# Attention in pairs of heads with mask and denominators on TensorE, and batch 0 routed during batch 1

## The diff under test

Heads go in 16 pairs. Each head's queries and keys lie in a group of 32 rows, where an even and an odd copy of the keys (two for each of two groups, four in all) zero the other head's 16 rows; the scores of a pair use two such row groups and two banks. A bfloat16 identity times a bfloat16 mask is added to the diagonal blocks by TensorE; VectorE only takes minima. The exponentials read the scores from PSUM, write to SBUF and sum nothing; the probabilities are turned back into the bank of the scores. The denominators come from matmuls with ones beside the values, and the values are divided after them, so GpSimd does nothing per head. Values of two heads share a group of 32 rows, so the projection has two contractions instead of four. ScalarE uses logarithm and exponential instead of a square root, and loads the Tanh table first of all. `residual`, `moments`, `normalise`, logits, choice and counts of batch 0 are placed in iterations 12 to 17 of the loop; `rank_experts`, `mark_experts` and `mark_places` are split by batch. Weights of the chosen eight come from the exponentials of the eight alone. Eight experts instead of six get their slots one at a time. The expert loop is otherwise the same.

```diff
-SCORES = 4
+SCORE_BANKS = 6
+EXPS = 4
 PROBS = 8
 ROWS = GATHERED * TOPK
 RANKS = TILES * TOPK
-SINGLES = 6
+SINGLES = 8
...
+            def scores(i):
+                heads = (2 * i, 2 * i + 1)
+                if 2 * i >= SCORE_BANKS:
+                    pe.wait_ge(probT_act, i - SCORE_BANKS // 2 + 1)
+                    pe.wait_ge(probT_dve, i - SCORE_BANKS // 2 + 1)
+                for qt, cols in enumerate((slice(0, P), slice(P, 3 * P))):
+                    for n in heads:
+                        b, g, y, j = head_of(n)
+                        rows = slice(HP * j, HP * j + HP)
+                        at = b * S
+                        nc.tensor.matmul(bank[n % SCORE_BANKS][:, cols], qT[rows, g, at + qt * P:at + qt * P + P],
+                                         kT[rows, y, g, at:at + qt * P + P], start=(qt == 0), stop=False,
+                                         skip_group_check=True)
+                for n in heads:
+                    for c in (0, 2):
+                        last = nc.tensor.matmul(bank[n % SCORE_BANKS][:, c * P:c * P + P], identb[:], maskb[:],
+                                                start=False, stop=True, skip_group_check=True)
+                    last.then_inc(scored, 1)
...
+            def values(quad):
+                pe.wait_ge(probT_act, 2 * quad + 2)
+                pe.wait_ge(probT_dve, 2 * quad + 2)
+                b, _, y, _ = head_of(4 * quad)
+                if y == 0 and quad:
+                    pe.wait_ge(attT_done, quad // 2)
+                for kt, first in ((0, 0), (1, P)):
+                    for den in (0, 1):
+                        for j in range(4):
+                            n = 4 * quad + j
+                            g = head_of(n)[1]
+                            weights = ones_of[:, y, :] if den else v_sb[:, QT * b + kt, 8 * g + 2 * j + y, :]
+                            last = nc.tensor.matmul(bank[6][HP * j:HP * j + HP, den * S + first:den * S + S], weights,
+                                                    probT[n % PROBS][:, kt * 2 * P:2 * P + kt * P],
+                                                    start=(y == 0 and kt == 0 and den == 0),
+                                                    stop=(y == 1 and kt == 1), skip_group_check=True)
+                last.then_inc(pv_done, 1)
...
+            queries(0)
+            pe.wait_ge(q_dve, 1)
+            pe.wait_ge(k_act, 1)
+            pe.wait_ge(consts, n_consts[0])
+            for i in range(PAIRS + 3):
+                if i < PAIRS:
+                    if i == 1:
+                        pe.wait_ge(k_act, GROUPS)
+                        pe.wait_ge(k_dve, GROUPS)
+                    if i == 2:
+                        pe.wait_ge(q_act, 1)
                     scores(i)
+                if i == 0:
+                    values_in()
+                    queries(1)
+                if i == 3:
+                    pe.wait_ge(v_dve, 2)
+                    pe.wait_ge(router_in, 16)
+                    turn_blocks([(router_sb[:, k * P:k * P + P], bank[6][:, k * E:k * E + E]) for k in range(KC)],
+                                router_turned)
+                    pe.wait_ge(v_act, 2)
+                    pe.wait_ge(wout_in, 16)
+                    turn_blocks([(wout_sb[:, o, g * P:g * P + P], bank[7][:, (g * KC + o) * P:(g * KC + o + 1) * P])
+                                 for g in range(GROUPS) for o in range(KC)], wout_turned)
+                if 0 <= i - 2 < PAIRS:
+                    turn_probs(2 * i - 4)
+                    turn_probs(2 * i - 3)
+                if i == 4:
+                    pe.wait_ge(rT_done, 1)
+                    pe.wait_ge(v_zeroed, 1)
+                if i >= 4 and i % 2 == 0:
+                    values(i // 2 - 2)
+                if i == 11:
+                    pe.wait_ge(woT_done, 1)
                     project(0)
+                if i == 14:
+                    turn_xn2(0)
+                if i == 15:
+                    logits(0)
+                if i == 17:
+                    pe.wait_ge(logits_exped, QT)
+                    count(0)
...
+            def keys(y):
+                nc.scalar.activation(kT[:, y, 0, :], bank[2][:], ACT.Copy, scale=parity[:, y:y + 1]).then_inc(k_act, 1)
...
+            def exps(n):
+                act.wait_ge(lows_done, n // 2 + 1)
+                if n >= EXPS:
+                    act.wait_ge(probs_turned, n - EXPS + 1)
+                scored_in, out_to = bank[n % SCORE_BANKS], prob[n % EXPS]
+                nc.scalar.activation(out_to[:, 0:P], scored_in[:, 0:P], ACT.Exp, bias=lows[:, n, 0:1], scale=-1.0)
+                nc.scalar.activation(out_to[:, P:3 * P], scored_in[:, P:3 * P], ACT.Exp, bias=low1[:, n:n + 1],
+                                     scale=-1.0).then_inc(exped, 1)
+
+            def keep_probs(n):
+                act.wait_ge(probs_turned, n + 1)
+                if n >= PROBS:
+                    act.wait_ge(pv_done, (n - PROBS) // 4 + 1)
+                copy(probT[n % PROBS], bank[n % SCORE_BANKS][:, 0:3 * P]).then_inc(probT_act, 1)
...
+            for i in range(PAIRS + 3):
+                if i < PAIRS:
+                    exps(2 * i)
+                    exps(2 * i + 1)
+                if i == 0:
+                    act.wait_ge(v_mm, 2)
+                    act.wait_ge(v_zeroed, 1)
+                    v_in = bank[7][:].rearrange("p (t h d) -> p t h d", t=QT, d=HD)
+                    for y in range(2):
+                        copy(v_sb[:, QT:2 * QT, y::2, y * HD:y * HD + HD], v_in[:, :, y::2, :]).then_inc(v_act, 1)
+                if i == 1:
+                    act.wait_ge(q_mm, 2)
+                    copy(qT[:, 1, :], bank[5][:]).then_inc(q_act, 1)
+                if i == 3:
+                    act.wait_ge(router_turned, 1)
+                    copy(rT[:].rearrange("p k n -> p (k n)"), bank[6][:, 0:KC * E]).then_inc(rT_done, 1)
+                    act.wait_ge(wout_turned, 1)
+                    copy(woT.rearrange("p g n -> p (g n)"), bank[7][:]).then_inc(woT_done, 1)
+                if 0 <= i - 2 < PAIRS:
+                    keep_probs(2 * i - 4)
+                if i == 12:
+                    spread(1, slice(0, QT))
+                if i == 14:
+                    keep_xn2T(0)
+                if i == 16:
+                    exp_logits(0)
...
+            def find_lows(i):
+                for n in (2 * i, 2 * i + 1):
+                    dve.wait_ge(scored, n + 1)
+                    last = v.tensor_reduce(lows[:, n, :], bank[n % SCORE_BANKS][:, 0:3 * P].rearrange("p (c k) -> p c k", c=3),
+                                           AX.X, ALU.min)
+                then(last)
+                v.tensor_tensor(low1[:, 2 * i:2 * i + 2], lows[:, 2 * i:2 * i + 2, 1], lows[:, 2 * i:2 * i + 2, 2],
+                                ALU.min).then_inc(lows_done, 1)
+
+            def keep_probs(n):
+                dve.wait_ge(probs_turned, n + 1)
+                if n >= PROBS:
+                    dve.wait_ge(pv_done, (n - PROBS) // 4 + 1)
+                v.tensor_copy(probT[n % PROBS], bank[n % SCORE_BANKS][:, 0:3 * P]).then_inc(probT_dve, 1)
+
+            def keep_values(group):
+                dve.wait_ge(pv_done, 2 * group + 2)
+                if group >= GROUPS:
+                    dve.wait_ge(projected, 1)
+                then(v.reciprocal(rden, bank[6][:, S:2 * S]))
+                v.tensor_tensor(attT[:, group % GROUPS, :], bank[6][:, 0:S], rden, ALU.mult).then_inc(attT_done, 1)
...
+            for i in range(PAIRS + 3):
+                if i < PAIRS:
+                    find_lows(i)
+                if i == 0:
+                    dve.wait_ge(v_mm, 1)
+                    dve.wait_ge(v_zeroed, 1)
+                    v_in = bank[6][:].rearrange("p (t h d) -> p t h d", t=QT, d=HD)
+                    for y in range(2):
+                        v.tensor_copy(v_sb[:, 0:QT, y::2, y * HD:y * HD + HD], v_in[:, :, y::2, :]).then_inc(v_dve, 1)
+                if 0 <= i - 2 < PAIRS:
+                    keep_probs(2 * i - 3)
+                if i >= 6 and i % 4 == 2:
+                    keep_values(i // 4 - 1)
+                if i == 12:
+                    residual(0)
+                    moments(range(QT))
+                if i == 13:
+                    normalise(1, range(QT), xn2_done)
+                if i == 16:
+                    choose(0)
+                if i == 17:
+                    weigh(0)
+                    place(0)
+            rank_experts(0)
+            residual(1)
+            moments(range(QT, TILES))
+            normalise(2, range(QT, TILES), xn2_done)
+            mark_experts(0)
+            mark_places(0)
+            choose(1)
+            mark_places(1)
+            weigh(1)
+            place(1)
...
-            for n in range(HEADS):
-                pool.wait_ge(inverted, n + 1)
-                for qt, cols in enumerate((slice(0, P), slice(P, 3 * P))):
```

(129 more changed lines are left out.)

494 lines of the change are left out of this document (177 added, 317 removed).

## What the kernel has to compute

```python
# B, S, H, NH, L = 2, 256, 256, 16, 64; HD = 16
qp = q @ Wq.T
k, v = split(latent_kv @ Wkv_expand.T, 2)
scores = einsum('bhqd,bhkd->bhqk', qh, kh) / sqrt(HD)
scores = where(causal, scores, finfo.min)
out = einsum('bhqk,bhkd->bhqd', softmax(scores), vh) ; return out @ Wout.T
...
# experts: E, I, TOP_K, CAPACITY = 64, 96, 8, 128
probs = softmax(x @ router_weight.T)
topw, topi = top_k(probs, 8); topw /= sum(topw)
# pos: the token's place in its expert's queue, in token order; places past 128 are dropped
h = silu(g) * u                      # g, u = split(xe @ gate_up_proj)
y = sum over the 8 of (h @ down_proj) * topw
...
x = x + tanh(g_xattn) * xattn(layernorm(x), ctx, ...)
x = x + tanh(g_ffn) * ffn(layernorm(x), ...)
```

## Baseline

| what | before |
|---|---|
| median of the runs | 254.25 us |
| the profiled execution: time, span | 252.79 us, 251.1 us |
| TensorE matmul busy | 208.8 us (83%) |
| VectorE, ScalarE, GpSimd busy | 158.3, 130.0, 114.6 us |
| first scores start | 24.78 us |
| last projection ends (residual starts) | 77.95 us |
| chain in the attention, one head: L461 turn, L451, L453 scores | 0.33 + 0.22 + 0.43 us |
| chain in the attention, values of four heads (L480, L484) | 0.57 + 0.22 us |
| granted TensorE clock 0 to 80 us; 80 to 90; 90 to 100; 100 to 130 | 1.00; 0.58; 0.50; 0.84 to 0.87 |

### Profiler output for the unedited kernel

One profiled execution on the slowest core, in us unless ns is written; L12 is line 12 of the kernel. 1 busy time (PEld: TensorE's weight loads), 2 busy tenths in 40 slices (PEclk: granted clock), 3 DMA queues, 4 the chain that ended last, 5 costly groups with the idle time before them and its releaser, 6 DMA issues.

```text
span 251.1 us, 4952 instructions
## 1 busy us (share of the span) xinstructions
PE 208.8 (83%) x1412; PEld 178.3 (71%) x1412; DVE 158.3 (63%) x572; ACT 130.0 (52%) x437; POOL 114.6 (46%) x170
## 2 busy tenths in 40 slices
PE   1978899998975613584999999999999999998970
PEld 1555776777643612473799999999999999997860
DVE  2691677629725296692467757766766767648783
ACT  2474999946961400532366566566566556453410
POOL 3600466624630007106455455455455455467760
PEclk9999999999999555879799999999999999999998
DMA  6999999995000203246799995554554554333433
GB/s 169 251 239 249 238 238 246 240 245 121 0 4 0 86 21 91 67 121 207 184 293 352 331 373 191 158 168 150 156 168 150 156 171 127 81 84 97 103 90 99
DMA packets 38302, 40.89 MB, mean 163 GB/s; under 512 B 4674, under 2 KB 35716, under 8 KB 38276
## 3 DMA queue, kind: packets, MB, share of 16 engines
q1 hardware_dynamic: 34436, 27.99, 42.7%
q0 software_dynamic: 3840, 12.59, 16.9%
HBM read 32.83 MB, written 7.74 MB: 162 GB/s over the span
## 4 chain that ended last, share of the span: by engine, by line
PE 60%; issue 10%; POOL 9%; ACT 7%; DVE 7%; DMA 5%; POOLq 1%; SPq 0%; DVEq 0%; ACTq 0%
PE bank L565 14%; PE bank L576 10%; PE bank L586 9%; POOL gate_w L385 6%; PE bank L555 5%; PE bank L453 3%; PE bank L395 3%; ACT work L648 3%; PE bank L461 3%; PE bank L492 3%; PE bank L592 2%; DMA xn<-xn_dram,slot_token 2%; PE bank L451 2%; ACT gate_w L625 2%; POOL xe L374 2%
## 5 line engine op out<-in xcount | busy, mean ns | idle before, releaser
L374 POOL DMA_INDIRECT gate_w<-xn_dram,slot_token x56 | 56.6, 1010 | 49.3 <-PE bank L565 47.4
L565 PE MATMUL bank<-gate_w,work 128*128 128x192 f32 x256 | 54.0, 335 | 0.0
L576 PE MATMUL bank<-y_high,scatter 128*128 128x256 f32 x156 | 48.1, 334 | 1.3 <-DVE y_low L923 1.2
L693 ACT ACTIVATE work<-bank,gate_w 128x256 f32<-128x256 f32 x56 | 26.6, 475 | 43.3 <-PE bank L586 41.6
L921 DVE CAST y_high<-work 128x256 fp32r<-128x256 f32 x64 | 25.6, 400 | 30.0 <-ACT work L693 30.0
L565 PEld LDWEIGHTS bank<-gate_w,work 128*128 128x128 f32 x256 | 41.7, 197 | 0.1
L357 POOL TENSOR_SCALAR work<-work,rrec 128x128 f32<-128x128 f32 x64 | 26.5, 429 | 32.3 <-DVE rrec L780 31.9
L576 PE MATMUL bank<-y_low,scatter 128*128 128x256 f32 x156 | 39.8, 282 | 0.0
L586 PE MATMUL bank<-down_all,work 96*128 96x256 f32 x128 | 39.4, 389 | 0.0
L648 ACT ACTIVATE work<-work,rmin 128x128 f32<-128x128 f32 x64 | 28.5, 448 | 8.5 <-DVE rmin L749 8.4
L680 ACT COPY work<-bank 128x256 f32<-128x256 f32 x64 | 24.0, 375 | 16.9 <-PE bank L555 16.9
(11 more groups left out here) (156 smaller groups left out, 333.7 us busy)
## 6 DMA issues: line engine op xcount, KB each, us to landing
gate_w<-_L_ffn_gate_up_proj_dram SPq DMA_DIRECT2D x16, 768.0 KB, 12.0
ye_dram<-work SPq DMA_DIRECT2D x50, 128.0 KB
down_all<-in_L_ffn_down_proj_dram SPq DMA_DIRECT2D x16, 384.0 KB, 10.6
gate_w<-xn_dram,slot_token POOLq DMA_INDIRECT x56, 3.6
x_sb<-in_x_dram SPq DMA_DIRECT2D x1, 512.0 KB, 3.9
xn_dram<-xn SPq DMA_DIRECT2D x4, 128.0 KB, 1.9
out_dram<-xn SPq DMA_DIRECT2D x4, 128.0 KB, 1.8
work<-in_L_xattn_Wq_dram SPq DMA_DIRECT2D x1, 256.0 KB, 3.7
```

The costliest lines, as they stand in the source:

```text
L374: pool.indirect_dma_start(out=rows, out_offset=None, in_=xn2_dram, in_offset=bass.IndirectOffsetOnAxis(ap=slot_token[:, e:e + 1], axis=0), ...
L565: last = nc.tensor.matmul(bank[3 + e % 2][:, 0:2 * I], xeT[e % 2][:, c, :], gate_w[:, e, c * 2 * I:(c + 1) * 2 * I], start=(c == 0), stop= ...
L576: last = nc.tensor.matmul(bank[6 + t // 2][:, t % 2 * H:t % 2 * H + H], scatter[e % 2][:, t * P:t * P + P], (y_high, y_low)[part][e % 2][: ...
L693: nc.scalar.activation(y_sb[e % Y_RING], y_bank(e)[:, 0:H], ACT.Copy, scale=weight_of(e)).then_inc(y_done, 1)
```

## Expected

It took setup steps, then TensorE in attention, short VectorE steps in routing and TensorE again as bounds; setup -10, attention +18, routing and expert start -11.5 gave near -3.5 us: 250 us, range 240 to 262.

## Timing with the edit

Run time went up by 10.1%.

The changed kernel is slower: 280.45 us (median of 10 runs, 276.83 to 284.27) against 253.39 us for the kernel before in the same comparison (251.81 to 254.89). The ratio is 1.1015, 95% interval 1.0957 to 1.1072, some 26 us.

What follows compares the result with a forecast made beforehand.

Steps and rivals of the forecast that it cites:

- The loop was read off the diff: Attention: next scores wait for ScalarE's probability copy, behind exponentials that need the previous pair's scores; priced at +18 us.
- Its size, 3.8 us a pair: Attention loop period: scores and mask 0.8, minima and join 1.25, exponentials 1.2, copy 0.46, hand-overs 0.1; against 2.6 before.
- The full clock: Attention: the 3.8 us period, summed without any fall of TensorE's granted clock.
- the sentence on the other side: Attention: slower if idle TensorE's clock falls or two heads' scores do not overlap; 0.7 us a period, 260 us; slower 0.39.
- Setup, 10 us gained: Before attention: fewer key copies, no Tanh load in the path, later turning; first scores at about 15 us, not 25.
- Attention in all, 72 us: First scores at 15 us to last residual's end at about 87: thirteen 3.8 us periods from about 26, then a tail.
- Routing and start of the experts, 11.5 us gained: After attention: 3.5 us less to first slot number, 3 less to all, 4 to 5 more hidden by eight single experts.
- the tail: Attention's end, after the thirteen periods up to the last residual's end: some 9 us.

## Review

### Why the kernel got slower, and where the prediction failed

The prediction was 250 us, faster, and the kernel takes 280.45 us (ratio 1.1015, 1.0957 to 1.1072). The direction was wrong. The loop that makes the kernel slower was seen, but it was priced at full clock and too short, and the setup was credited with 8.3 us that it did not gain.

**Main cause.** The change ties TensorE, VectorE and ScalarE into one serial loop per pair of heads. ScalarE copies the turned probabilities of pair i-2 only after the exponentials of pair i; those need the minima of pair i's scores; and the scores of pair i+1 need that copy, because they reuse its bank. So each pair pays scores and mask 1.18 us, minima and join with hand-over about 1.5, exponentials about 1.1 and the copy 0.4, one behind the other: 4.21 us at full clock. The kernel before spent 0.98 us a head on scores and turning, back to back on TensorE. Moving that one copy before the exponentials, with every instruction kept, brought the kernel from 280.45 to 261.39 us and the ratio to the kernel before from 1.1015 to 1.0192, some 21 of the 26 us.

**The clock made the loop dearer.** TensorE, which was busy 47.7 of 52 us in the old attention, was busy 66.7 of 91 us in the new one, part of that at half speed. Its granted clock was 0.79 on average there, where the old attention had 1.00. Six of the twelve periods from pair 3 to pair 15 took 5.3 to 6.8 us instead of 4.2, 11.2 us more together. Five of the six, with 10.1 us of this, began with their score matmuls at half clock (1.65 instead of 0.92 us), after TensorE had waited 1.6 to 3.3 us for ScalarE's copy; two of the five also hold work that comes once, 1.45 us of turning weights and 0.66 of turning tokens. In the sixth VectorE's inversion of 1.76 us stood before the minima, because slow value matmuls had pushed it there; in a period at full clock the same inversion added 0.15 us.

When TensorE was given 1.3 us of useless matmuls in every second pair, the clock stayed at 1.00 from pair 5 on and the last ten periods took 43.9 instead of 49.0 us. The total stayed at 279.41 us: the start of the attention took 5.9 us more in that kernel's profile, before any of the useless matmuls, and these lengthened its end. The Trainium skill says in "TensorE: Matmul & The Clock Gate", section "What's actually happening", that the default state is throttled and activity releases the throttle, and in "HAM oscillation — how this bites in real kernels" that a kernel whose matmuls wait for a DMA between short bursts can start each burst throttled again. The alternation of 0.92 and 1.65 us for the same score matmuls, here behind waits for ScalarE, agrees with it. How long a wait it takes is not shown: behind waits of 2.29 us the scores ran once in 0.92 us and twice in 1.65. So the waits of the loop keep the low clock coming back; it held at 1.00 over the ten periods once they were filled, and also once the copy was moved. It is no main cause of its own: at full clock the loop still takes 4.2 us a pair (4.4 with the useless matmuls in it), against 3.5 with the copy moved.

**The denominators on TensorE are not the main cause.** They doubled the value matmuls. With them left out, the attention behind the scores of pair 4, where the first of them would stand, took 66.8 us against 69.7, since TensorE mostly waits longer, at a granted clock of 0.69 instead of 0.79 over ten periods. That kernel took 288.69 us all the same; 4.5 us of it were lost before pair 4 and 8.6 behind the attention, for a reason that stays open. With the copy moved the work counts for more: there, a pair with values fills TensorE for 3.28 us without a gap, where two heads took 1.96 us of scores and turning plus 0.4 of values before (four heads' values: 0.57 + 0.22 us).

**The steps of the prediction, one by one.** It forecast 3.5 us less, and the two profiles differ by 24.1 us more.

- *The loop was read off the diff*: right. Its mechanism, scores, minima, exponentials, copy, next scores, is the chain that the profile shows. The prediction priced it, as 18 us more in the attention, and took it for less than the gains elsewhere.
- *Its size, 3.8 us a pair*: too small. At full clock it is 4.21. The scores and the mask took 1.18 us and not 0.8: two heads took 0.92 us of scores in two row groups, where one head alone took 0.65. Minima, join and hand-over took 1.5 and not 1.35. Over twelve periods the 0.41 us are 5 us.
- *The full clock*: this was the step that failed most. It stood in the sentence on the other side, as 0.7 us a period and 260 us, and was left out of the sum. The score matmuls alone lose 0.73 us at half clock, the values and denominators another 1.28, and the five periods that began at half clock lost 10.1 us, the work that comes once included. Together with the size this makes the twelve periods 14.4 us longer than predicted.
- *Setup, 10 us gained*: the step that failed next, by 8.3 us; 1.7 were gained. The copies and the table load left the path as forecast, but TensorE started at 8.9 instead of 5.4 us since weights and context landed later, key matmuls (3.71 us) and the queries of the first group (3.77 us) remained in series, and both ran at about 1.1 us per 128x512 record, where the queries of before took 0.59. Holding back the stream of expert weights did not change this beyond chance (first scores at 22.35 us, against 22.38 to 23.08 in kernels that did not); what delays the inputs stays open.
- *Attention in all, 72 us*: it took 90.3. Beside the 14.4 us of the twelve periods, 2.8 lie in the first three pairs (13.8 instead of 11) and about 1.8 in the tail. The first three pairs could as well have cost 4 to 6 us more: in four other profiles, of kernels with the same instructions on TensorE there, they took 17.7 to 19.7 us.
- *Routing and start of the experts, 11.5 us gained*: the size was right, 11.4 us. Residual to first slot number took 12.1 instead of 15.4 us, from there to all slot numbers 16.6 instead of 20.2, and what follows 4.5 us less, where 4 to 5 were forecast from the two more experts handled singly. No run tests that reason; what follows the attention took 160.4 to 170.4 us in kernels that do not differ there, so that the last 4.5 us may be luck in part.

**What stays open.** With ScalarE's copy moved, a loss of 1.9% remains against the kernel before (1.2 to 2.7%, some 5 us). In the profiles its attention takes 71.5 us against 53.2, and everything else 12.4 us less. In the chain stand TensorE's value and denominator matmuls (1.44 us every second pair), the inversion (1.77 us in each fourth pair) and VectorE's minima (1.03 us). How these share the rest was not taken apart. Moving VectorE's copy as well changed nothing (260.91 us, ratio 1.0187). The inversion replaced by a copy gave 279.95 us in runs from 272.62 to 280.76, too wide to price it.

### What to carry to other kernels

Write down, for each buffer that the next step reuses, which instruction frees it and what stands before that instruction in its engine's program order; if the way leads back through the step's own result, the stage is a loop whose period is the sum of its parts, however idle the engines are. Put the copy that frees a bank before the work that waits for new data. When such a loop makes TensorE wait between bursts, price its matmuls at half clock in the sum itself and not in a side remark, and expect little from taking matmuls out of it: here the denominators' matmuls were worth 2.9 us of 69.7, and the place of one copy 18.8 us of 90.3.

### What was not expected of the hardware

- VectorE inverts 128x256 float32 values in 1.76 us, where a copy or a product of that size takes 0.42 us. The Trainium skill, "VectorE: DVE Perf Modes", section "First, the fixed hardware budget", says that the reciprocal is an iterative divide with a repeat count of 8; it gives no time.
- The kernel with 64 matmuls fewer had the lower clock (0.69 against 0.79 over ten periods of the loop), and the one with more had 1.00.
- The same instructions at the start of the attention ran at either clock from profile to profile: the value and query matmuls behind the first scores took 3.9 us together in three profiles and 6.5 to 7.6 in four.
- The granted clock that the profile shows cannot be relied on early in the kernel. In the first 20 us it is 1.00 while 128x512 matmul records took 1.1 us, about twice as long as later. With the useless matmuls added it is 1.00 up to 50 us, while the scores took 1.65 us as they do at half clock elsewhere. The duration of like records tells the level better.
